# One layer on eight cores: order of the last first-stage products, place of the ternary conversion, and the engine of one scaled copy

### What is the reference?

```python
h = LN(x); hp = shift(h)                    # attention part
xr, xk, xv = (mu * h + (1 - mu) * hp for mu in (mu_r, mu_k, mu_v))
r, k, v = sigmoid(xr @ Wr.T), xk @ Wk.T, xv @ Wv.T
ek = exp(tm_u + k)
x1 = x + (r * (ek * v / (ek + 1e-8))) @ Wout.T
h2 = LN(x1); h2p = shift(h2)                # channel mixing
xr2, xk2 = (mu * h2 + (1 - mu) * h2p for mu in (cm_mu_r, cm_mu_k))
x2 = x1 + sigmoid(xr2 @ cm_Wr.T) * (relu(xk2 @ cm_Wk.T) ** 2 @ cm_Wv.T)
x3 = LN(x + x2)
scale = mean(abs(W))                        # ternary feed-forward
w_t = clip(round(W / (scale + 1e-10)), -1, 1)
out = LN(x3 + (x3 @ (w_t * scale).T + bias))
```

### Which lines change?

The last three slices of r, k and v (13 to 15) run product by product: all nine units of r, then of k, then of v. Their gates are kept in a new tile of 18 rows, which lies over the ternary buffers and the scaled copies. Twelve instead of 24 ternary chunks are converted in the first stage, at the v evictions of slices 10 to 12; eight run beside ck as before, and the last twelve beside the cv evictions. Slot 17 is not used by cr and cv, and slot 16 by cv's last slice alone. The scaled copies for cr's mixings are made by GpSimd into `sqt`, through a semaphore of their own, between its weight loads.

```diff
@@ -20,7 +20,8 @@
 HEAD = 5
 EARLY = 9
 TAIL = 4
-FF1 = 24
+FF1 = 12
+LAST = 13
 C_SHIFT = float(-math.log(float(np.float32(1e-8))))
 EPS_LN = 1e-5
 FFN_EPS = 1e-10
@@ -36,10 +37,11 @@
     order = [(w, s, b) for b in range(2) for w in "rkv" for s in range(3)]
     order += [(w, s, b) for s in (3, 4) for w in "rkv" for b in range(2)]
     order += [(w, s, 2) for w in "rkv" for s in (2, 3, 4)]
-    for s in range(HEAD, SL):
+    for s in range(HEAD, LAST):
         order += [(w, s, b) for w in "rkv" for b in range(3)]
         if s < HEAD + 2:
             order += [(w, s - HEAD, 2) for w in "rkv"]
+    order += [(w, s, b) for w in "rkv" for s in range(LAST, SL) for b in range(3)]
     order += [("o", s, b) for b in range(3) for s in range(SL)]
     order += [("ck", s, b) for b in range(3) for s in range(SL)]
     for s in range(SL - TAIL):
@@ -90,8 +92,10 @@
     rkv = [7, 8, 9, 10, 11, 12, 13, 16, 17, 7, 10, 13, 8, 11, 16]
     rkv += [(9, 7, 8, 12, 10, 11, 13)[i % 7] for i in range(39)]
     freed = rkv[47:54]
-    by_o = freed[:5] + list(range(7)) + freed[5:] + [14, 15]
-    ring4 = [j for j in by_o if 8 <= j <= 14] + [16, 17]
+    by_o = freed[:4] + list(range(7)) + freed[4:] + [14, 15]
+    ring4 = [j for j in by_o if 8 <= j <= 14]
+    ring5 = ring4[31 % 7:] + ring4[:31 % 7]
+    after_ck = [ring4[i % 7] for i in range(31)] + [16, 17] + ring5
     slots = []
     for i, key in enumerate(keys):
         if key[0] in "rkv":
@@ -101,7 +105,7 @@
         elif key == ("f8", 7):
             slots.append(15)
         else:
-            slots.append(ring4[(i - 86) % len(ring4)])
+            slots.append(after_ck[i - 86])
     count, use, prev = {}, [], []
     holder = {}
     for i, key in enumerate(keys):
@@ -170,6 +174,7 @@
     RS = GRID + 14 * 4096
     r_t = at("r_t", [128, 3, XP], F32, RS + 3 * 1376)
     s_t = at("s_t", [128, 3, XP], F32, RS)
+    gates = at("gates", [128, 18, XP], F32, RS)
     XIN = RS + 6 * 1376
     wsl += [at(f"wsl{16 + j}", [128, CH, 128], BF16, XIN + 4096 * j) for j in range(2)]
     w8 += [at(f"w8_{16 + j}", [128, 2, CH, 128], FP8, XIN + 4096 * j) for j in range(2)]
@@ -235,6 +240,7 @@
     s_zs, s_halo = sem("s_zs"), sem("s_halo")
     s_a2, s_lk, s_lr, s_gx = sem("s_a2"), sem("s_lk"), sem("s_lr"), sem("s_gx")
     s_fk, s_fr = sem("s_fk"), sem("s_fr")
+    s_ar = sem("s_ar")
     s_rl = sem("s_rl")
     s_t1 = sem("s_t1")
     s_x3b, s_x5, s_abt = sem("s_x3b"), sem("s_x5"), sem("s_abt")
@@ -243,9 +249,8 @@
     def mix_step(b, s):
         return [(b, 1, s)] + ([(b + 1, 0, s)] if b < 2 else [])
 
-    MIX = [(0, 0, k) for k in range(16)]
-    MIX += [key for b in range(3) for s in range(SL) for key in mix_step(b, s)]
-    MIXI = {key: i for i, key in enumerate(MIX)}
+    def rmix(m):
+        return sqt[:, m // 2 % 2, m % 2, :]
 
     def ff(i):
         return (ffst if i < 2 else ffst2)[:, i % 2, :]
@@ -263,8 +268,15 @@
             return zb[k // 8][:, k % 8:k % 8 + size, :]
         return za[:, k:k + size, :]
 
-    def gate(s, b):
-        return TRIPLES.index((s, b)) % 3
+    def r_gate(s, b):
+        if s < LAST:
+            return gates[:, 3 + TRIPLES.index((s, b)) % 3, :]
+        return gates[:, 6 + 3 * (s - LAST) + b, :]
+
+    def k_gate(s, b):
+        if s < LAST:
+            return gates[:, TRIPLES.index((s, b)) % 3, :]
+        return gates[:, (15 + 3 * (s - LAST) + b) % 18, :]
 
     def mix1(m):
         return (aT if m % 8 < 4 else aT2)[:, m % 4, :]
@@ -332,6 +344,7 @@
                 if t >= 4:
                     e.wait_ge(s_tern, t - 3)
             else:
+                e.wait_ge(s_ed, EV[("v", SL - 1, 2)])
                 e.wait_ge(s_tern, max(FF1, t - 1))
             j = tern_buffer(t)
             e.dma_start(out=ff_dst(j), in_=half(t)).then_inc(s_ff[j], 16)
@@ -374,11 +387,13 @@
             if w == "f8":
                 e.wait_ge(s_wts[0], 32 * (s + 1))
                 e.wait_ge(s_wts[1], 32 * (s + 1))
+                if j == 17:
+                    e.wait_ge(s_tern, 32)
                 if j == 15:
                     e.wait_ge(s_ed, EV[("cv", 15, 2)])
                 e.dma_start(out=w8[j][:, :, :, :], in_=wts[s]).then_inc(s_w[j], 16)
             else:
-                if w in ("cr", "cv") and j >= 16:
+                if w in ("cr", "cv") and j == 16:
                     e.wait_ge(s_tern, 32)
                 e.dma_start(out=wsl[j][:, :, :], in_=wt[w][s]).then_inc(s_w[j], 16)
 
@@ -431,6 +446,18 @@
             load(i)
             i += 1
 
+        def scaled_r(b, k):
+            m = 16 * b + k
+            lo = lo_of("ck", b)
+            e.wait_ge(s_z, z_count(2 + b) + k // 4 + 1)
+            if m == 0:
+                e.wait_ge(s_fQ, FOLD[(5, 7)] + 1)
+            if m >= 4:
+                e.wait_ge(s_lr, m - 3)
+            e.tensor_scalar(rmix(m)[:, lo:W], X[:, b, k + 1, lo + 1:343], c2["mug"][:, 1, k:k + 1],
+                            vec[:, V_B2, k:k + 1], ALU.mult, ALU.add).then_inc(s_ar, 1)
+
+        ADD_AT = {LOAD[("cr", s)]: g for g, s in enumerate((3, 7, 10, 14))}
         e.wait_ge(s_z, z_count(3))
         e.tensor_copy(zs[:, :, :], X[:, 0, 1:17, 2:4]).then_inc(s_zs, 1)
         while LOADS[i] != ("ck", 12):
@@ -441,8 +468,14 @@
         while LOADS[i][0] == "ck":
             load(i)
             i += 1
-        fix(zs, c2, 1, Xh[:, 0, 0:16, 2], s_lr, 16, (s_fk, 1), s_fr, 20)
-        ADD_AT = {LOAD[("cr", s)]: g for g, s in enumerate((3, 7, 10, 14))}
+        for b in range(3):
+            for s in range(SL):
+                scaled_r(b, s)
+                if (b, s) == (1, 1):
+                    fix(zs, c2, 1, Xh[:, 0, 0:16, 2], s_lr, 16, (s_fk, 1), s_fr, 20)
+                while b == 2 and s >= 2 and i not in ADD_AT and FREE_AT[i] <= U[("ck", s - 1, 2)]:
+                    load(i)
+                    i += 1
         while i < len(LOADS):
             if i in ADD_AT:
                 for b in range(3):
@@ -603,16 +636,22 @@
             lo = lo_of(w, b)
             e.wait_ge(s_mm, U[key] + 1)
             if w in ("r", "k"):
-                g = gate(s, b)
                 t = TRIPLES.index((s, b))
-                if t >= 3:
-                    e.wait_ge(s_ed, EV[("v", *TRIPLES[t - 3])])
-            if w == "cr":
-                g = b
+                if s < LAST:
+                    if t >= 3:
+                        e.wait_ge(s_ed, EV[("v", *TRIPLES[t - 3])])
+                elif w == "r" and (s, b) == (LAST, 0):
+                    e.wait_ge(s_abs, 32)
+                    e.wait_ge(s_tern, FF1)
+                    for i in range(2):
+                        e.wait_ge(s_wts[i], 16 * FF1 // 2)
+                    e.wait_ge(s_l1, 144)
+                elif w == "k" and (s, b) == (LAST + 1, 0):
+                    e.wait_ge(s_ed, EV[("v", LAST - 1, 2)])
             if w == "cr" and s >= 1:
                 e.wait_ge(s_ed, EV[("cv", s - 1, b)])
             if w == "k":
-                e.activation(s_t[:, g, lo:W], bank(key)[:, lo:W], AF.Sigmoid,
+                e.activation(k_gate(s, b)[:, lo:W], bank(key)[:, lo:W], AF.Sigmoid,
                              bias=ush[:, s:s + 1]).then_inc(s_ea, 1)
             elif w == "f8":
                 i = 16 * b + s
@@ -620,8 +659,10 @@
                     e.wait_ge(s_x5, i - 3)
                 e.activation(aT[:, i % 4, lo:W], bank(key)[:, lo:W], AF.Identity,
                              bias=vec[:, V_FB, s:s + 1], scale=scale_t[:, 0:1]).then_inc(s_ea, 1)
-            elif w in ("r", "cr"):
-                e.activation(r_t[:, g, lo:W], bank(key)[:, lo:W], AF.Sigmoid).then_inc(s_ea, 1)
+            elif w == "r":
+                e.activation(r_gate(s, b)[:, lo:W], bank(key)[:, lo:W], AF.Sigmoid).then_inc(s_ea, 1)
+            elif w == "cr":
+                e.activation(r_t[:, b, lo:W], bank(key)[:, lo:W], AF.Sigmoid).then_inc(s_ea, 1)
             else:
                 i = U[key] - U[("ck", 0, 0)]
                 e.activation(tmp[:, i % 2, lo:W], bank(key)[:, lo:W], AF.Relu).then_inc(s_rl, 1)
@@ -664,12 +705,11 @@
             e.activation(dst[:, :, 1 + lo:343], src, AF.Square).then_inc(s_sq, 1)
 
         def scaled2(b, j, k):
-            m = MIXI[(b, j, k)]
+            m = 16 * b + k
             lo = lo_of("ck", b)
             e.wait_ge(s_z, z_count(2 + b) + k // 4 + 1)
             if m >= 4:
-                bb, jj, kk = MIX[m - 4]
-                e.wait_ge(s_lr if jj else s_lk, 16 * bb + kk + 1)
+                e.wait_ge(s_lk, m - 3)
             e.activation(aT[:, m % 4, lo:W], X[:, b, k + 1, lo + 1:343], AF.Identity,
                          bias=vec[:, V_B2, k:k + 1],
                          scale=c2["mug"][:, j, k:k + 1]).then_inc(s_a2, 1)
@@ -716,18 +756,23 @@
         for s in range(2, HEAD):
             evict("k", s, 2)
         h = 0
-        for s in range(HEAD, SL):
-            for w, t, b in [(w, s, b) for w in "rk" for b in range(3)]:
-                evict(w, t, b)
-                if (w, t, b) == ("r", SL - 1, 2):
```

(38 more changed lines are left out.)

### What does the profiler show before the change?

How to read it: one execution, slowest core, us unless ns; L and a number is a source line. 1 busy time by engine, 2 the same in 40 slices (tenths; PEclk the granted TensorE clock), 3 DMA queues, 4 the chain that set the end, 5 groups by cost and what they waited for, 6 DMA issues and landing times.

```text
span 1106.5 us, 19075 instructions; the slowest of 8 cores (1090.5 to 1106.5 us)
## 1 busy us (share of the span) xinstructions
PE 1004.7 (91%) x6342; PEld 654.3 (59%) x6342; DVE 605.6 (55%) x903; ACT 429.3 (39%) x785; POOL 96.6 (9%) x182
## 2 busy tenths in 40 slices
PE   5979999999999999498998889999999997899990
PEld 3546566666666666255665556666666664566660
DVE  4977892111116545253988766422333348767887
ACT  4877682433331111011234777611111123365331
POOL 2100001000000002000022000201101000000000
PEclk9988888889999999798999979999999998999995
DMA  9831609999989999993599114999877701200213
GB/s 217 162 103 20 91 7 151 241 226 209 216 195 185 187 216 213 204 236 122 171 184 203 31 31 96 209 208 209 175 145 160 147 20 57 77 1 1 103 78 127
DMA packets 44303, 155.86 MB, mean 141 GB/s; under 512 B 4912, under 2 KB 9136, under 8 KB 44208
## 3 DMA queue, kind: packets, MB, share of 16 engines
q0 software_dynamic: 19872, 74.52, 40.1%
q1 hardware_dynamic: 19152, 54.76, 17.2%
q10 hardware_dynamic: 5184, 25.36, 6.9%
HBM read 195.40 MB, written 21.10 MB: 196 GB/s over the span
## 4 chain that ended last, share of the span: by engine, by line
PE 62%; DMA 14%; DVE 9%; issue 8%; ACT 5%; SPq 1%; DVEq 1%; ACTq 0%; POOL 0%; POOLq 0%
PE ps L530 59%; DMA ffst<-wt_ffn 4%; DMA wts<-w_t 4%; DMA zb<-xB 3%; DMA wsl<-wt_o 3%; ACT aT L598 2%; DVE x4b L822 1%; DVE X L822 1%; DVE S L884 1%; DVE S L881 1%; PE ps L469 1%; ACT aT L673 1%; PE ps L474 1%; DVE x4a L822 1%; PE ps L484 1%
## 5 line engine op out<-in xcount | busy, mean ns | idle before, releaser
L530 PE MATMUL ps<-M,wsl 128*128 128x342 bf16 (+1 forms) x2304 | 361.4, 323 | 11.1 <-POOL M L424 9.4
L530 PEld LDWEIGHTS ps<-M,wsl 128*128 128x128 bf16 x2304 | 234.3, 102 | 138.0 <-issue 13.6
L530 PE MATMUL ps<-mb,wsl 128*128 128x342 bf16 (+2 forms) x1536 | 236.1, 317 | 31.3 <-DVE mb L854 14.5
L530 PE MATMUL ps<-Xh,wsl 128*128 128x342 bf16 (+1 forms) x1536 | 224.0, 308 | 0.0
L530 PEld LDWEIGHTS ps<-mb,wsl 128*128 128x128 bf16 x1536 | 152.6, 100 | 114.8 <-issue 34.6
L530 PEld LDWEIGHTS ps<-Xh,wsl 128*128 128x128 bf16 x1536 | 149.8, 98 | 74.5 <-issue 0.8
L624 ACT ACTIVATE r_t<-ps 128x342 f32<-128x342 f32 (+2 forms) x96 | 43.5, 453 | 253.6 <-PE ps L530 247.1
L530 PE MATMUL ps<-Xh,w 128*128 128x342 bf16 (+1 forms) x768 | 113.1, 310 | 0.0
L852 DVE TENSOR_TENSOR tmp<-ps,s_t 128x342 f32<-128x342 f32 (+1 forms) x48 | 24.5, 510 | 156.3 <-PE ps L530 101.4
L530 PEld LDWEIGHTS ps<-Xh,w 128*128 128x128 fp8e4 x768 | 75.7, 99 | 37.8 <-issue 1.0
L947 DVE TENSOR_TENSOR tmp<-ps,r_t 128x342 f32<-128x342 f32 (+1 forms) x48 | 24.6, 512 | 132.3 <-PE ps L530 132.3
(11 more groups left out here) (106 smaller groups left out, 807.7 us busy)
## 6 DMA issues: line engine op xcount, KB each, us to landing
ffst<-wt_ffn SPq DMA_DIRECT2D x64, 512.0 KB, 10.5
wsl<-wt_r POOLq DMA_DIRECT2D x18, 512.0 KB, 10.2
wsl<-wt_k POOLq DMA_DIRECT2D x18, 512.0 KB, 10.1
wsl<-wt_v POOLq DMA_DIRECT2D x18, 512.0 KB, 10.1
X<-xB ACTq DMA_DIRECT2D x12, 688.0 KB, 19.0
x1s<-X ACTq DMA_DIRECT2D x12, 688.0 KB, 10.6
wsl<-wt_o POOLq DMA_DIRECT2D x16, 512.0 KB, 25.8
wsl<-wt_ck POOLq DMA_DIRECT2D x16, 512.0 KB, 17.9
```

What stands on the lines that cost most here:

```text
L530: mm = e.matmul(bank(key)[:, lo:W], lhs[:, k, :], rhs, start=(k == 0), stop=(k == CH - 1))
```

### How long did it take before?

| | us |
|---|---|
| median of 3 runs | 1102.66 (1101.38 to 1102.89) |
| the profiled execution, its own time | 1108.04 |
| its span on core 6, the slowest | 1106.5 |
| spans of the eight cores | 1090.5 to 1106.5 |
| TensorE matmuls busy (core 6) | 1004.7 (91%) |
| VectorE busy | 605.6 (55%) |
| ScalarE busy | 429.3 (39%) |
| GpSimd busy | 96.6 (9%) |

### What was expected?

The prediction took TensorE to bound the kernel almost everywhere, at 143 ns a matmul. Its terms, 24 + 7 - 3 = 28 us, led from 1102.7 to 1075 us, between 1062 and 1092 in 8 cases of 10.

### Did it help?

New time over old: 0.9742, so faster.

The kernel after takes 1073.65 us (median; 1072.99 to 1074.75) against 1102.02 us of the kernel before in the same rounds: ratio 0.9742, 95% interval 0.9727 to 0.9758, 28.4 us less. The spans of the eight cores in the profiled execution are 1061.1 to 1072.1 us.

A forecast was written before the change was run, and what follows sets the result against it.

The forecast's parts named there:

- The turn to the output products: Between 440 and 520 us, 29 us of TensorE time are lost; 24 expected back, VectorE behind it, 88% busy, keeping some.
- The reason named for it first: At the turn, 14.5 us are two waits for last gated products on VectorE, whose ternary chunk waits for a store.
- What the prediction listed behind it: Slots over k's mixings free nine units before the end, not three; X loads eighteen before, not six; no separate size.
- One copy less on ScalarE: 600 to 660 us: TensorE waits for mixings and sums; one copy moved to GpSimd gives 7 us back.
- The condition: The 7 us at 600 to 660 us come only if a GpSimd copy takes below 2 us; no row had that size.
- The chunks beside the later weights: Twelve chunks load beside later weights, with seven slots instead of nine, where DMA share was 0.75; cost 3 us.
- The rival: GpSimd copies of 4 us or more pace the squared products, some 190 us instead of 110; about 1158 us; slower 0.05.

### Why the total was right and one of its reasons was not

The main cause of the 28.4 us is the product order of the last three slices, on top of the twelve ternary chunks moved away. The turn, below, is the point where the r, k, v products end and the output products begin. The order opens places in SBUF, over the mixings of r and of k, while the v units still run. So X, the input that the output products are added to, and the output weights load ahead of the turn, in time in which the DMA engines stand half idle once the chunks are moved: their share from 400 to 420 us is 0.43 to 0.50 over the cores with the chunks moved alone, and 0.79 to 0.91 in the kernel after. The ladder of kernels shows what each part gives. The o stage goes from the last r, k, v matmul to the last eviction of an output product, the ck stage from there to the last squared product.

| kernel | time, us | ratio to before | o stage, us | ck stage, us |
|---|---|---|---|---|
| before | 1102.0 | 1 | 151.4 | 121.9 |
| twelve ternary chunks later, nothing else | 1099.4 | 0.9956 (0.9921 to 0.9990) | 145.2 | 121.8 |
| and the product order | 1081.6 | 0.9815 (0.9799 to 0.9832) | 125.5 | 122.2 |
| and the copies on GpSimd (the kernel after) | 1073.7 | 0.9742 (0.9727 to 0.9758) | 125.4 | 116.1 |

The stage times are medians of the eight cores' traces. By the medians the chunks gave 2.7 us, the product order 17.7, the copies 8.0; by the ratios, in which each kernel is compared with before in its own rounds, 4.8, 15.5 and 8.0. The product order was measured only with the chunks moved, since its gates lie over the ternary buffers: with the chunks in place the DMA share ahead of the turn was 0.90 or more on every core, and no run shows what the order would give there.

- **The turn to the output products gives 24 us.** Right in size: the stage from the last r, k, v matmul to the last eviction of an output product went from 151.4 to 125.4 us, 26.0 us. The prediction kept back 5 of the 29 us lost there for a VectorE 88% busy behind the turn. What is left in the same 80 us of the kernel after (core 3) is 6.4 us, and its only wait is 3.2 us for an output weight, none for VectorE; some 2 us are the granted clock of 0.96. So what was kept back was near what stayed, but for another cause.
- **The reason named for it first was the wrong one.** The prediction read in the chain of waits that ternary chunks waiting for stores held up the last evictions of v, and put 14.5 us of TensorE's idle time to that. The wait was real, and the chunks made it: with the chunks moved later alone it is gone. But the stage is only 6.2 us shorter, since TensorE then waits 14.8 us for output weights (core 7), where it had waited 7.1 (core 6); over the eight cores 14.5 to 17.1 us, from 5.1 to 10.1. The kernel before with only the loads of twelve chunks left out ends the same way, at 145.3 us. With the twelve chunks moved and the bytes of their loads put back the stage takes 146.4 us, 1.2 us more than without them, so in that order the bytes are not what costs either. The wait for VectorE stood in front of the wait for DMA: the weights would have been late anyway. The step that failed is reading the two waits side by side as if each could be given back by itself.
- **What the prediction listed behind it was the cause.** "Frees the slots nine units before the end instead of three, and starts loading X eighteen units before instead of six" was given no size of its own. (The slots are the seven places for output weights over the mixings of k; the end is that of the v units.) With X issued at its old place in the kernel after, the stage takes 141.4 us; with the seven slots filled at their old time, 143.3 us; with both as in the kernel after, 125.4 us. With one of them late the product order is thus worth only 3.8 or 1.9 us of the 145.2 it started from. Either one put late is enough to lose nearly all: the DMA engines then have a stretch of 20 us ahead of the turn with a share of 0.41 to 0.66, and what they did not load there comes behind it, where they are full. The Trainium skill, "DMA: Bandwidth & Descriptors", section "Issuing engines are not separate DMA queues", says that transfers started by different engines end up on the same 16 DMA engines and interleave; the trace agrees: X is issued by ScalarE and the weights by GpSimd, and X issued late makes TensorE wait 7.4 to 11.8 us for weights over the cores, against at most 3.2 in the kernel after.
- **Part of the loss is the clock.** In the kernel before TensorE ran 150 matmuls between 440 and 480 us (core 6), 21.4 us of work at 143 ns, and was busy 25.5 us at a granted clock of 0.83 and then 0.75. The other 14.5 us of the 40 are waiting. So the lower clock, granted while TensorE waits and runs by turns, costs 4.1 us there; the kernel after (core 3) has 0.96 in that stretch, and 1.00 from 480 to 520 us.
- **One copy less on ScalarE gives 7 us in the squared products.** Right in mechanism and size: with everything else as in the kernel after and the copies back on ScalarE, the stage takes 122.2 us instead of 116.1, and the time is 8.0 us longer; what the 1.9 us beyond the stage are stays open. VectorE's idle time ahead of its multiply-adds, waiting for copies, is 43.4 us there (core 0), against 10.2 for GpSimd and 14.9 for ScalarE in the kernel after (core 3). The condition, a GpSimd copy below 2 us, holds: 0.88 us in the median, 0.95 in the mean, two of 48 above it.
- **The chunks beside the later weights cost 3 us, with seven slots instead of nine.** They cost nothing: the stage of the later weights (cr and cv) takes 234.4 us, where it took 234.7 before, though the DMA share over 140 us of it rose from 0.75 to 0.85. TensorE ran 964 matmuls in these 140 us at a clock of 1.00.
- **The rival.** GpSimd copies of 4 us or more would have paced the squared products. The longest of 48 took 2.4 us.
- **The sum.** Forecast were 24 + 7 - 3 = 28 us, measured 28.4. The closeness is partly luck: the o stage gave 2.0 us more than forecast and the later weights cost 3 less, while the squared products gave 1.2 less and the first stage took 2.7 us longer.

Left open is the first stage: its median is 433.6 us before and 436.3 after, and lies between 434.6 and 437.5 in the kernels tried, with 428 to 442 on single cores. No run tells this from scatter.

### What carries over to other kernels?

Where two waits stand one behind the other, removing the first shows the second: before putting a size to a wait, ask when the next input would have been there. Look at the DMA share on both sides of a turn. Half idle before and full after can mean that what is missing is a place to load into; then an order of work that ends the use of one buffer early is worth more than taking bytes out. Here that sign appeared only once the ternary chunks were moved: in the kernel before, the share ahead of the turn was 0.90 or more. All the transfers that fall due at the turn have to fit ahead of it: with X late, or with the seven weights late, four fifths or more of the gain was lost (16.0 and 17.9 of 19.7 us).

### What did the runs show of the hardware?

VectorE's multiply-adds and GpSimd's copies, both reading SBUF, slow each other. In the stretch of the squared products (560 to 690 us), the multiply-adds took 572 and 573 ns in the mean with the copies on ScalarE (L965, core 0); in the kernel after, beside GpSimd's copies, they took 622 and 607 (L981, core 3), and the other cores agree within some ns but for one mean of 599:

```profile
L965 DVE SCALAR_TENSOR_TENSOR Xh<-X,c2ng,aT 128x342 bf16<-128x342 f32 (+1 forms) x47 | 26.9, 572 | 43.4 <-ACT aT L697 43.4
L965 DVE SCALAR_TENSOR_TENSOR mb<-X,c2ng,aT 128x342 bf16<-128x342 f32 x32 | 18.3, 573 | 0.4 <-issue 0.4
L981 DVE SCALAR_TENSOR_TENSOR Xh<-X,c2ng,sqt 128x342 bf16<-128x342 f32 (+1 forms) x48 | 29.9, 622 | 11.0 <-POOL sqt L457 10.2
L981 DVE SCALAR_TENSOR_TENSOR mb<-X,c2ng,aT 128x342 bf16<-128x342 f32 x32 | 19.4, 607 | 15.5 <-ACT aT L713 14.9 <-PE ps L563 0.6
```

And the copies themselves spread from 612 to 2405 ns (least, median, greatest):

```profile
L457 POOL TENSOR_SCALAR sqt<-X,c2mug,vec x48: 612/880/2405, 571.3 to 677.8; 128x342 f32<-128x342 f32 x32, 128x340 f32<-128x340 f32 x16
```

Instruction by instruction in that trace, the 11 copies with no VectorE instruction beside them took 628 to 637 ns, and each copy above 637 ns had one beside it. The 52 multiply-adds with no copy beside them took 559 to 585 ns, the other 44 took 654 in the mean and up to 962.

The Trainium skill, "SBUF — State Buffer", section "SBUF: two separate sides", says that a VectorE operation with two SBUF inputs and a GpSimd operation that reads SBUF take turns on one shared port pair, each holding it for a whole instruction. The trace agrees in that both slow only beside the other; whether each is held for whole instructions no run here shows. The price, 50 and 34 ns on an operation that is not TensorE's own, was small beside the 6 us that the copies gave.
